# Softplus with 1+e on ScalarE, both directions' dt at once, and new orders in a bidirectional state-space layer

## The diff under test

Softplus: u = 1 + e moves from VectorE to ScalarE; e / (u - 1) is computed before ln(u) is there, and where u - 1 is 0, e itself is added to max(v, 0) ahead of it. dt, its product with A and the floor are computed for both directions in one instruction each. The end of s minus s is read from PSUM, before s itself is copied. The lists of steps of all five engines get new orders, in the opening, in the loop and in the last scan.

```diff
@@ scalar
+            def soft_one(b):
+                act.wait_ge(e_ready, b + 1)
+                nc.scalar.activation(u1[:], e[:], ACT.Identity, bias=cst[:, 3, 0:1]).then_inc(u_ready, 1)
@@ scalar, last_scan
                 decay(b, 1, 1)
-                bound(b, 1, 3)
-                gate(b, 1, NT - 1)
                 bound(b, 1, 4)
...
                 decay(b, 1, 7)
+                gate(b, 1, NT - 1)
                 last_square(b, 0)
@@ vector
-            def soft_one(b):
-                dve.wait_ge(e_ready, b + 1)
-                dve.tensor_scalar(u1[:], e[:], 1.0, None, ALU.add).then_inc(u_ready, 1)
+            def soft_small(b):
+                dve.wait_ge(e_ready, b + 1)
+                dve.wait_ge(du_ready, b + 1)
+                dve.scalar_tensor_tensor(r2[:], du[:], 0.0, e[:], ALU.is_equal, ALU.mult).then_inc(small_ready, 1)
+
+            def soft_base(b):
+                dve.wait_ge(small_ready, b + 1)
+                dve.scalar_tensor_tensor(base[:], v[:], 0.0, r2[:], ALU.max, ALU.add).then_inc(base_ready, 1)
+
             def soft_ratio(b):
-                dve.wait_ge(ln_ready, b + 1)
                 dve.wait_ge(rq_ready, b + 1)
-                dve.tensor_tensor(r1[:], lnu[:], rq[:], ALU.mult).then_inc(r1_ready, 1)
-
-            def soft_fill(b):
-                dve.wait_ge(r1_ready, b + 1)
-                dve.scalar_tensor_tensor(r2[:], du[:], 0.0, r1[:], ALU.is_equal, ALU.add).then_inc(r2_ready, 1)
+                dve.tensor_tensor(ratio[:], e[:], rq[:], ALU.mult).then_inc(ratio_ready, 1)
             def soft_log1p(b):
-                dve.wait_ge(r2_ready, b + 1)
-                dve.tensor_tensor(r3[:], r2[:], e[:], ALU.mult).then_inc(r_ready, 1)
+                dve.wait_ge(ln_ready, b + 1)
+                dve.wait_ge(ratio_ready, b + 1)
+                dve.tensor_tensor(r3[:], lnu[:], ratio[:], ALU.mult).then_inc(r_ready, 1)
-            def dt_value(b, d):
-                cols = slice(NH * d, NH * d + NH)
+            def dt_value(b):
+                dve.wait_ge(base_ready, b + 1)
                 dve.wait_ge(r_ready, b + 1)
-                dve.scalar_tensor_tensor(dt[:, d], v[:, :, cols], 0.0, r3[:, :, cols], ALU.max, ALU.add).then_inc(dt_ready[d], 1)
+                dve.tensor_tensor(dt[:].rearrange("p d c h -> p c d h"), r3[:].rearrange("p c (d h) -> p c d h", d=2),
+                                  base[:].rearrange("p c (d h) -> p c d h", d=2), ALU.add).then_inc(dt_ready, 1)
...
-            def dt_floor(b, d):
-                dve.wait_ge(adt_ready[d], b + 1)
-                dve.tensor_scalar(al[:, d], adt[:, d], A_FLOOR, None, ALU.max).then_inc(al_ready, 1)
-
-            def s_copy(phase, it, d):
+            def dt_floor(b):
+                dve.wait_ge(adt_ready, b + 1)
+                dve.tensor_scalar(al[:], adt[:], A_FLOOR, None, ALU.max).then_inc(al_ready, 1)
+
+            def s_copy(phase, it, b, d):
                 ps, free = misc(phase, it, f"{d}S")
-                dve.tensor_copy(s_all[:, d].rearrange("p s h c -> p s c h"), ps[:, 0:2 * NCH].rearrange("p (s c h) -> p s c h", s=2, c=NC)).then_inc(free, 1)
...
+                dve.tensor_copy(s_all[:, d, 1].rearrange("p h c -> p c h"), ps[:, NCH:2 * NCH].rearrange("p (c h) -> p c h", c=NC)).then_inc(ends_ready, 1)
+                dve.wait_ge(ends_ready, 2 * b + d + 1)
+                dve.tensor_tensor(wd[:, d].rearrange("p (c h) -> p c h", c=NC), s_all[:, d, 1].rearrange("p h c -> p c h"),
+                                  ps[:, 0:NCH].rearrange("p (c h) -> p c h", c=NC), ALU.subtract).then_inc(wd_ready, 1)
+                dve.tensor_copy(s_all[:, d, 0].rearrange("p h c -> p c h"), ps[:, 0:NCH].rearrange("p (c h) -> p c h", c=NC)).then_inc(free, 1)
@@ vector, reversed_scan
                 state(phase, it, b, 1, 2)
+                soft_log1p(nxt)
+                mix(phase, it, b, 0, 0)
+                dt_value(nxt)
+                dt_decay(nxt)
+                mix(phase, it, b, 0, 1)
+                dt_floor(nxt)
                 conv(nxt, 0, 2, 1)
+                conv(nxt, 0, 3, 1)
                 conv(nxt, 0, 2, 2)
+                outputs(b, 1, 0)
+                outputs(b, 1, 1)
+                conv(nxt, 0, 3, 2)
                 conv(nxt, 0, 2, 3)
-                mix(phase, it, b, 0, 0)
-                soft_log1p(nxt)
...
@@ tensor, reversed_scan
...
+                project(nxt, 0, 2)
                 squares(phase, it, b, 0)
-                project(nxt, 0, 2)
...
                 mix(phase, it, b, 0, 2)
+                mix(phase, it, b, 0, 3)
+                project(nxt, 0, 5)
                 s_transposed(phase, it, nxt, 0)
-                project(nxt, 0, 5)
-                mix(phase, it, b, 0, 3)
@@ gpsimd, forward_scan
                 decayed_x(phase, it, b, 0, 0)
                 decayed_x(phase, it, b, 0, 1)
+                mean_square(phase, it, 1)
+                rms_root(last, 1)
+                decayed_state(phase, it, b, 0, 1)
+                decayed_x(phase, it, b, 0, 2)
                 decayed_c(b, 0, 0)
-                decayed_state(phase, it, b, 0, 1)
-                mean_square(phase, it, 1)
...
```

More of the change, by code:

```diff
@@ L116, in build @@
         v, na, e, u1, du, dd, rq, r2, r3 = (sb(n, [P, NC, 2 * NH]) for n in "v na e u1 du dd rq r2 r3".split())
-        lnu, r1 = na, dd
+        lnu, ratio = na, rq
+        base = sb("base", [P, NC, 2 * NH])
         ss = sb("ss", [P, 2, NC])
@@ L778, in last_scan @@
                 last_transposed(b, 1)
+                tail_banks(b)
                 last_feed(0)
@@ L1025, in reversed_scan @@
                 conv_start(nxt, 0, 1)
+                decay(b, 1, 2)
+                decay(b, 1, 3)
                 soft_exp(nxt)
-                decay(b, 1, 2)
+                soft_one(nxt)
+                bound(b, 1, 4)
+                soft_log(nxt)
                 conv_start(nxt, 0, 2)
-                decay(b, 1, 3)
-                soft_log(nxt)
-                bound(b, 1, 4)
                 decay(b, 1, 4)
@@ L1034, in reversed_scan @@
                 bound(b, 1, 5)
+                bound(b, 1, 6)
                 decay(b, 1, 5)
+                decay(b, 1, 6)
                 conv_start(nxt, 0, 4)
-                bound(b, 1, 6)
-                row_copy(phase, it, 0)
-                decay(b, 1, 6)
                 bound(b, 1, 7)
                 decay(b, 1, 7)
+                row_copy(phase, it, 0)
                 row_decays(phase, it, 0)
@@ L1054, in first_scan @@
                 gate(b, 0, NT - 1)
+                decay_e(b, 0)
                 decay_w(b, 0)
                 conv_start(b, 1, 0)
+                b_tokens(phase, it, 0)
                 bound(b, 0, 0)
-                b_tokens(phase, it, 0)
-                decay(b, 0, 0)
+                row_copy(phase, it, 1)
                 conv_start(b, 1, 1)
                 bound(b, 0, 1)
+                conv_start(b, 1, 2)
                 bound(b, 0, 2)
-                conv_start(b, 1, 2)
-                row_copy(phase, it, 1)
+                decay(b, 0, 0)
+                decay(b, 0, 1)
+                row_decays(phase, it, 1)
                 bound(b, 0, 3)
-                row_decays(phase, it, 1)
-                decay_e(b, 0)
-                decay(b, 0, 1)
+                decay(b, 0, 2)
+                decay(b, 0, 3)
                 conv_start(b, 1, 3)
-                conv_start(b, 1, 4)
-                decay(b, 0, 2)
                 bound(b, 0, 4)
-                decay(b, 0, 3)
                 bound(b, 0, 5)
@@ L1081, in first_scan @@
                 conv_end(b, 1, 0)
-                gate(b, 1, 5)
                 conv_end(b, 1, 1)
+                norm1_scale(b + 1, 0)
                 conv_end(b, 1, 2)
@@ L1086, in first_scan @@
                 conv_end(b, 1, 4)
+                norm1_scale(b + 1, 1)
+                gate(b, 1, 5)
+                norm1_scale(b + 1, 2)
                 gate(b, 1, 6)
-                norm1_scale(b + 1, 0)
-                norm1_scale(b + 1, 1)
-                norm1_scale(b + 1, 2)
                 norm1_scale(b + 1, 3)
@@ L1097, in last_scan @@
                 bound(b, 1, 0)
+                bound(b, 1, 1)
                 b_tokens(phase, it, 1)
-                bound(b, 1, 1)
+                bound(b, 1, 2)
                 decay_e(b, 1)
                 decay(b, 1, 0)
-                bound(b, 1, 2)
+                bound(b, 1, 3)
                 decay(b, 1, 1)
-                bound(b, 1, 3)
-                gate(b, 1, NT - 1)
                 bound(b, 1, 4)
@@ L1178, in forward_scan @@
                 if ahead:
+                    norm1_scale(b + 1, 0)
+                    norm1_scale(b + 1, 1)
+                gate(b, 1, 5)
+                if ahead:
                     norm1_scale(b + 1, 2)
+                gate(b, 1, 6)
+                gate(b, 1, 7)
+                if ahead:
                     norm1_scale(b + 1, 3)
-                gate(b, 1, 7)
             def opening():
```

(172 more changed lines are left out.)

306 lines of the change are left out of this document (132 added, 174 removed).

## The computation

```python
def _mamba2(x, Win, convw, convb, dtb, Alog, Dsk, normw, Wout):   # D_INNER 512, D_STATE 64, NHEADS 8, HEADDIM 64
    z, xBC, dt = jnp.split(x @ Win, [D_INNER, D_INNER + CONV_CH], axis=-1)
    xBC = _silu(conv1d_depthwise_causal(xBC, convw, 4 taps) + convb)
    xs, Bm, Cm = jnp.split(xBC, [D_INNER, D_INNER + D_STATE], axis=-1)
    dt = jax.nn.softplus(dt + dtb)
    dA = jnp.exp(dt * -jnp.exp(Alog))
    def step(h, inp):
        h = dA_t[:, :, None, None] * h + jnp.einsum('bh,bn,bhp->bhpn', dt_t, B_t, x_t)
        return h, jnp.einsum('bn,bhpn->bhp', C_t, h)
    y = (scan(step) + Dsk[:, None] * xs).reshape(b, l, D_INNER) * _silu(z)
    return (y * rsqrt(mean(y * y) + 1e-05) * normw) @ Wout

n = _layernorm(x)
out_rev = flip(_mamba2(flip(n), b...))
x = x + concatenate([_mamba2(n, f...), out_rev], axis=-1) @ Wo + bo
n = _layernorm(x)
return x + n @ W.T + b + (n @ V_r) @ C.T
```

## The kernel as it stood

| what | value |
|---|---|
| median of three runs | 621.29 us |
| the profiled execution's own time | 616.25 us |
| its span | 614.5 us |
| granted TensorE clock over the span | 1.0 |
| PE busy | 579.9 us (94%) |
| ACT busy | 532.6 us (87%) |
| DVE busy | 500.0 us (81%) |
| POOL busy | 409.6 us (67%) |

### Profiler output for the unedited kernel

The page is one execution under the profiler, slowest core; times in us unless marked ns, Lnnn a source line. Parts: engine busy times, 40 slices in busy tenths (PEclk is TensorE's granted clock), DMA queues, the critical chain, the costliest instruction groups (busy, mean ns, idle before and its releaser), DMA issues.

```text
span 614.5 us, 13710 instructions
## 1 busy us (share of the span) xinstructions
PE 579.9 (94%) x4320; PEld 460.1 (75%) x4320; DVE 500.0 (81%) x991; ACT 532.6 (87%) x1184; POOL 409.6 (67%) x427
## 2 busy tenths in 40 slices
PE   2997999999999999999999999999999999999986
PEld 2775778787778878787787877778777777778774
DVE  3689698976989689895889869897798958899473
ACT  4799998988898898988989888997989889898952
POOL 1017939786587865878487874969648785788923
PEclk9999999999999999999999999999999999999999
DMA  7644706146080731519052370706416081442601
GB/s 209 194 138 132 200 19 175 43 106 214 2 214 0 215 103 68 148 24 290 4 151 64 81 237 1 214 0 184 134 30 185 1 242 42 122 97 78 209 1 34
DMA packets 42009, 70.71 MB, mean 115 GB/s; under 512 B 6464, under 2 KB 29056, under 8 KB 41984
## 3 DMA queue, kind: packets, MB, share of 16 engines
q1 hardware_dynamic: 41984, 70.40, 40.4%
HBM read 59.37 MB, written 4.72 MB: 104 GB/s over the span
## 4 chain that ended last, share of the span: by engine, by line
PE 33%; DVE 31%; issue 14%; ACT 11%; POOL 9%; DVEq 1%; DMA 0%; POOLq 0%; ACTq 0%; SPq 0%
DVE xc L1368 12%; DVE bs L1395 6%; PE mi L611 5%; PE pj L477 4%; ACT bs L958 4%; PE pj L479 4%; PE pj L478 4%; PE py L570 4%; PE mi L677 3%; POOL yg L1884 2%; PE py L588 2%; POOL sq L1898 2%; DVE yg L1414 2%; DVE xres L1435 2%; POOL xw L1863 2%
## 5 line engine op out<-in xcount | busy, mean ns | idle before, releaser
L1368 DVE SCALAR_TENSOR_TENSOR xc<-pj,cw,xc 128x509 f32<-128x509 f32 (+2 forms) x240 | 173.1, 738 | 12.3 <-ACT xc L925 11.4
L958 ACT ACTIVATE bs<-bs,s_all 128x128 f32<-128x128 f32 x512 | 160.1, 390 | 0.3
L477 PE MATMUL pj<-xnt_hi,w_hi 128*128 128x512 f32 x288 | 125.4, 435 | 0.2
L1884 POOL TENSOR_TENSOR yg<-yg,sz 128x512 f32<-128x512 f32 x60 | 77.0, 1289 | 72.5 <-DVE yg L1414 72.5
L479 PE MATMUL pj<-xnt_hi,w_lo 128*128 128x512 f32 x288 | 114.1, 396 | 0.0
L478 PE MATMUL pj<-xnt_lo,w_hi 128*128 128x512 f32 x288 | 113.8, 395 | 0.0
L611 PE MATMUL mi<-wc,yg 128*128 128x256 f32 x480 | 111.1, 382 | 0.1
L611 PEld LDWEIGHTS mi<-wc,yg 128*128 128x128 f32 x480 | 89.8, 190 | 14.2 <-DVE xres L1435 1.0
L1395 DVE TENSOR_TENSOR bs<-bs,gm 128x512 f32<-128x512 f32 x128 | 84.8, 676 | 2.9 <-ACT bs L964 2.5
L1863 POOL TENSOR_TENSOR xw<-xdt,w_end 128x512 f32<-128x512 f32 x48 | 49.6, 1047 | 47.7 <-ACT w_end L943 46.1
L964 ACT ACTIVATE bs<-bs 128x512 f32<-128x512 f32 x128 | 78.6, 623 | 1.1
(11 more groups left out here) (149 smaller groups left out, 1014.9 us busy)
## 6 DMA issues: line engine op xcount, KB each, us to landing
bs<-rows_dram SPq DMA_DIRECT2D x64, 512.0 KB, 6.6
es<-rows_dram SPq DMA_DIRECT2D x64, 192.0 KB, 6.9
cc<-bcm SPq DMA_DIRECT2D x32, 128.0 KB, 2.3
xres<-in_x SPq DMA_DIRECT2D x8, 512.0 KB, 3.7
out<-ot SPq DMA_DIRECT2D x32, 128.0 KB, 6.0
xin<-in_x SPq DMA_DIRECT2D x7, 512.0 KB, 5.2
cz<-bcm SPq DMA_DIRECT2D x16, 128.0 KB, 2.6
yg<-in_fwin SPq DMA_DIRECT2D x2, 320.0 KB, 3.5
```

The lines of the kernel that those rows point to most:

```text
L477: pe.matmul(ps[:], hi(k), xnt_hi[:, k, :], start=(k == 0), stop=False)
L958: i = nc.scalar.activation(bs[:, h, Q * c:Q * c + Q], bs[:, h, Q * c:Q * c + Q], ACT.Relu, bias=s_all[:, d, 0, h, c:c + 1], scale=-1.0)
L1368: i = dve.scalar_tensor_tensor(xc[:, t, to], pj[bank][:, of], cw[:, d, t, KW - 1 - s:KW - s], xc[:, t, to], ALU.mult, ALU.add)
L1884: pool.tensor_tensor(yg[:, d, p, :], yg[:, d, p, :], sz[:, d, p, :], ALU.mult).then_inc(yg_ready, 1)
```

## Forecast, written ahead of the run

The prediction took TensorE to bound the loop and ScalarE to be the last scan's chain. Gains of 3.5 (loop), 1.5 (first scan) and 3.1 us (last scan) sum to 8.1, from 621.3 to about 613 us, range 604 to 621.

## Timing with the edit

Faster: a run takes 2.7% less time than it did.

The changed kernel takes 603.77 us (602.06 to 604.53, six runs) against 621.27 us before (615.8 to 622.79, six runs). The ratio is 0.9732, with a 95% interval of 0.9691 to 0.9773; it is that of the means, 603.59 to 620.22 us. The profiled executions took 603.06 us (span 601.3 us) and 616.25 us (span 614.5 us).

A forecast was written before the change was run, and what follows sets the result against it.

The forecast's parts named there:

- the loop's term: Loop: shorter TensorE waits for al, and a share of those for the masked decays, give 0.5 us a batch, 3.5 in all.
- 1.67 us a batch: Loop: a batch of 72.3 us less 70.63 us of busy matmuls, the most it could return, some 12 us over seven.
- The first scan's 1.5 us: First scan, outside the loop: the reversed decays leave the chain (adt 0.92 us, with dt and floor beside it), gaining 1.5 us.
- The last scan's 3.1 us: Last scan: ScalarE's gate moves behind the last exponential, saving two 1.28 us table loads and 0.60 us of gate: 3.1 us.
- The rival: Reversed scan: late third convolution tile holds its projection bank, 1 us wait in each of seven batches; 624 us, no separate chance.
- I had reckoned 1.5 us: Loop: the change would take about 1.5 us of work off VectorE in a batch.

## Review

### Why the prediction was right in its direction and wrong in its size

**What made the kernel faster.** The main cause is the new lists of steps of the five engines: taken together, they took stalls out of TensorE's loop. With the old arithmetic in the new lists the kernel took 606.69 us (ratio 0.9789 to before); with the new arithmetic in the old lists it took 616.59 us (0.9942); with both, 603.77 us (0.9732), against 621.27 us before. A batch of the loop went from 72.31 us to 70.71 by the orders alone, to 71.49 by the arithmetic alone, and to 70.19 by both; the two gains overlap.

**The direction and the bound held.** I forecast faster, with TensorE as the bound of the loop and VectorE's work worth only what it shortens of TensorE's waits. The trace agrees: with the new arithmetic alone VectorE's busy time fell by 2.1 us in a batch and the batch by 0.8 us.

**The step that failed: the loop's term, 0.5 us a batch.** I took two waits of the weight loads, for the decay rates al and a share of that for the masked decays, and made 3.5 us of seven batches. Measured were 2.04 us a batch over six batches (433.84 to 421.59 us), over four times as much, or about 14.3 us in seven. With it the forecast of 613 us, and its low end of 604, missed 603.77 us. Three readings were wrong:

- I took 1.67 us a batch, the span less TensorE's busy time, for the most that the loop could give back. The batch lost 2.10 us, of which only 1.23 us were idle in that row; the other 0.87 us had counted as busy, though the matmuls are the same. Where nothing holds TensorE up, the records of its matmuls overlap, and a stall shows as idle time only behind the overlap. In the reversed scan the first matmul of the state starts 0.07 us ahead of the end of the scores after the change, and started 0.26 us behind it before: 0.33 us of stall, of which the row shows 0.26 us as idle. The Trainium skill warns of the busy share in "Perfetto Trace Analysis", "Identifying the Most-Contended Engine": that of the matmuls is no good measure of how near the engine is to its limit, as they are pipelined. Here the traces agree, by these 0.87 us. A warning stood in the page before: the chain of waits ran through TensorE for only 33% of the span, and through VectorE for 31%; after, through TensorE for 86%. This share is a sign that stalls are there, and no measure of them: with only VectorE's loop lists new it was 63%, and that kernel took 625.96 us, longer than the one with 33%.
- I put the whole gain down to less work on VectorE, and gave the lists no term. But with the new arithmetic in the old lists, the weight loads' wait for al stayed at 0.7 us, and with the old arithmetic in the new lists it was gone: what mattered was where dt and its floor stand on VectorE, now ahead of the third convolution tile, and not how many instructions they take. VectorE's loop lists decide it: with those alone put back the wait was there again (0.8 us), and with those alone new it was gone. Stalls also went where I had named no wait: 0.32 us at the scores of the reversed scan and 0.30 us at the first token transposes of direction 1, both by the orders alone.
- I took al and the masked decays for the longest waits. The 0.9 us of the masked decays are the sum of two, the longer of 0.6 us, and the same view has another wait as long as al's, of the state's weight load for x times dt, which I gave no term:

```profile
PEld mi L557 <- DVE xdt L1380: 0.7, 1, 0.7
```

In the batch from 254.8 us on it lies in the forward scan, where direction 1's dt, its product with A and the floor stand ahead of xdt on VectorE and took 0.80, 0.91 and 0.73 us, each beside a GpSimd instruction. That part of the scan got 0.63 us shorter, and the third state with its neighbours 0.56 us. The arithmetic alone gave as much at both, as these three instructions are gone from there.

**The first scan's 1.5 us did not come.** Up to the loop the changed trace takes 71.06 us against 70.09. Its clock was at half, 1.2 GHz, from 53.9 to 57.3 us, where the trace before has full clock. With the old order of the opening's loads the kernel took 604.08 us, so the loads are not the cause. With only the last scan's gate put back, the same opening and first scan took 69.65 us, without such a stretch. So the stretch goes with 1.4 us, and of the forecast 1.5 us only 0.4 us show at full clock; no run here takes the other steps of the first scan one by one.

**The last scan's 3.1 us were there on ScalarE, but did not reach the end whole.** Seventh batch and last scan got 3.36 us shorter, of which a batch of the loop accounts for about 2.0, so some 1.3 us are the last scan's, an estimate: with the gate out of the way, TensorE's mixes and outputs follow on one another and set it. The tail then lost 1.45 us; its clock was at half from 593.2 to 596.7 us. The tail had no term in my sum. With the gate alone put back between the exponentials the kernel took 605.72 us, 1.95 us more. In the two traces the terms thus come out at 14.3 us for the loop, -1.0 for the start, 1.3 for the last scan and -1.45 for the tail: 13.2 us, against my 3.5, 1.5, 3.1 and nothing.

**The rival did not happen.** I feared that the third convolution tile, behind the dt chain, would hold its projection bank. The projection three tiles on takes 1.58 us up to the next block of matmuls in the changed trace (1.47 before), and TensorE's only wait in a batch after the change is another, 0.2 us for xw. Lists that don't fit do cost time, by other waits: with VectorE's loop lists alone in the old order the kernel took 675.54 us, and with these lists alone in the new order 625.96 us, both slower than before (621.06 us beside them). The longest waits of TensorE were there for the second norm (3.8 us in a batch) and for s (1.5 us). VectorE's old lists beside the others' new ones thus cost 54 us, three times what the whole set gains, and its new lists beside the others' old ones 5 us.

**What stays open.** The traces differ by 13.2 us and the medians by 17.5. The clock goes with this: the trace before is of an execution at full clock, 616.25 us, and other executions of the kernel before took 618.3 to 621.1 us at a mean clock of 0.994, that of the changed trace, and 621.7 to 623.4 us at 0.989. The traces of nearly the same kernels have stretches of half clock at different places of the start and tail (tails of 22.4 to 27.4 us, against 21.39 us in the trace before, which has full clock); why they fall where they do is not shown. Nor is it shown which single moves in the lists of TensorE, ScalarE, GpSimd and sync carry the gain; the runs split the lists only into VectorE's and the rest.

### What to carry to other kernels

Before setting a ceiling on what a loop can give back, read the chain of waits beside the busy row: here TensorE was 94% busy and the chain only a third TensorE, and there were stalls inside the busy time. The share of the chain doesn't tell how much they cost; the spacing of the matmuls' starts does. Where engines walk fixed lists, treat the lists as one schedule: ask at what place each list produces and consumes a tile, and change them together; the gain of one list alone can be the opposite of its gain in the set. Moving an instruction earlier can be worth more than making it shorter: here the orders alone gave 1.6 us a batch and the arithmetic alone 0.8 us.

### What the runs showed of the hardware

Small VectorE instructions on SBUF took several times longer beside GpSimd. In the kernel before, u = 1 + e takes 0.95 us and u - 1 takes 0.54 us for 64 elements a partition, and each ends just behind the GpSimd instruction that was running; in the opening, with nothing on GpSimd beside them, the same two took 0.19 and 0.18 us (start us, us; first VectorE, then GpSimd):

```profile
298.12 0.95 DVE L1304 TENSOR_SCALAR u<-e 128x64 f32<-128x64 f32 x1
299.11 0.54 DVE L1308 TENSOR_SCALAR du<-u 128x64 f32<-128x64 f32 x1
```

```profile
298.01 1.01 POOL L1869 TENSOR_TENSOR es<-cc,es 128x384 f32<-128x384 f32 x1
298.98 0.62 POOL L1877 TENSOR_TENSOR hs<-hst,e_end 128x256 f32<-128x256 f32 x1
```

The one ends at 299.07 us with es at 299.02, the other at 299.65 with hs at 299.60. All seven batches behind the opening show the same, with VectorE's end 0.05 us behind GpSimd's each time. With the new arithmetic in the old orders u - 1, now alone, falls beside GpSimd again and takes 943 ns; in the new orders the same instruction takes 184 ns.

```profile
L1311 DVE TENSOR_SCALAR du<-u 128x64 f32<-128x64 f32 x1 | 0.9, 943 | 0.0
```

```profile
294.83 0.18 DVE L1311 TENSOR_SCALAR du<-u 128x64 f32<-128x64 f32 x1
```

The end of s minus s had the same trouble with both operands in SBUF (eight of its 16 took 0.73 to 0.99 us, each ending 0.07 us behind a GpSimd instruction), and lost it with one in PSUM: after the change seven of the 16 lie inside es on GpSimd and took 0.21 us like the others (minimum, median and maximum in ns over the 16 of a run, before and after):

```profile
L1356 DVE TENSOR_TENSOR wd<-s_all x16: 203/473/989, 31.1 to 565.9; 128x32 f32<-128x32 f32 x16
```

```profile
L1358 DVE TENSOR_TENSOR wd<-s_all,mi x16: 205/210/215, 31.2 to 546.4; 128x32 f32<-128x32 f32 x16
```

The Trainium skill gives a reason in "SBUF — State Buffer", "SBUF: two separate sides": VectorE and GpSimd share a pair of SBUF ports, an exclusive lock held for a whole instruction; a VectorE instruction takes it with two inputs in SBUF or in a mode with two ports. The trace agrees for u and u - 1, whose ends follow those of es and hs, and for the end of s minus s. One case goes against a plain overlap rule: in the changed trace u - 1 takes 183 to 185 ns in all seven batches, although a GpSimd power on four elements is running beside it.

So the 3.2 us that VectorE lost in a batch are not 3.2 us of arithmetic: much of what went was waiting for GpSimd, inside the instructions' own times. An estimate: u, u - 1, dt, its product, the floor and the end of s minus s took 5.4 us together in the batch from 254.8 us on, and would take 1.8 us if each ran as short as the shortest of its line in that trace. I had reckoned 1.5 us.
